# Attention slots in another order: values and denominators behind the scores, x turned at the slot's end

**Profile.** One profiled execution on the slowest core, in us unless ns is written; L12 is line 12 of the kernel. 1 busy time (PEld: TensorE's weight loads), 2 busy tenths in 40 slices (PEclk: granted clock), 3 DMA queues, 4 the chain that ended last, 5 costly groups with the idle time before them and its releaser, 6 DMA issues.

```text
span 735.4 us, 13472 instructions
## 1 busy us (share of the span) xinstructions
PE 721.2 (98%) x4154; PEld 415.0 (56%) x4182; DVE 573.6 (78%) x1235; ACT 488.4 (66%) x680; POOL 302.2 (41%) x341
## 2 busy tenths in 40 slices
PE   8999999999999999999999999999999999999997
PEld 7666767676766667676656444444444444444443
DVE  7889787878777777867776688878888888888874
ACT  3597555565655555564654787888778877788773
POOL 4767555555545555523555133223322333223300
PEclk9999999999999999999999999999999999999999
DMA  9876635353443535256195565655546554555452
GB/s 312 298 267 227 211 116 171 103 170 133 139 135 124 177 95 171 90 177 234 60 330 178 123 136 130 136 150 145 137 120 154 147 143 118 141 150 143 129 104 76
DMA packets 126654, 115.84 MB, mean 158 GB/s; under 512 B 87955, under 2 KB 88979, under 8 KB 126607
## 3 DMA queue, kind: packets, MB, share of 16 engines
q1 hardware_dynamic: 126319, 115.24, 53.4%
q10 hardware_dynamic: 288, 0.00, 0.0%
HBM read 71.70 MB, written 23.07 MB: 129 GB/s over the span
## 4 chain that ended last, share of the span: by engine, by line
PE 84%; DVE 5%; issue 4%; ACT 4%; POOL 2%; POOLq 0%; DVEq 0%; ACTq 0%
PE bank L888 13%; PE bank L874 12%; PE bank L712 12%; PE bank L872 12%; PE bank L783 12%; PE bank L689 4%; PE bank L692 4%; PE bank L763 4%; PE bank L727 4%; PE bank L767 3%; PE bank L679 2%; PE bank L750 2%; ACT hid L1090 1%; ACT gate L1083 1%; PE bank L731 1%
## 5 line engine op out<-in xcount | busy, mean ns | idle before, releaser
L874 PE MATMUL bank<-w_tern,xq_b 128*128 128x512 bf16 x512 | 194.0, 379 | 1.6 <-issue 0.8
L872 PE MATMUL bank<-w_tern,xq_b 128*128 128x512 bf16 x497 | 188.4, 379 | 2.2 <-DVE hid L1368 2.2
L989 ACT ACTIVATE probs<-bank 128x512 f32<-128x512 f32 x128 | 66.1, 603 | 99.9 <-PE bank L750 99.9
L888 PE MATMUL bank<-w_tern,hid_t 128*128 128x512 bf16 x499 | 128.1, 379 | 0.7
L1083 ACT ACTIVATE gate<-bank,s_gu 128x512 f32<-128x512 f32 x128 | 86.5, 678 | 54.0 <-PE bank L874 53.5
L1368 DVE TENSOR_TENSOR hid<-bank,gate 128x512 f32<-128x512 f32 x128 | 88.1, 688 | 38.1 <-ACT gate L1083 35.5
L575 POOL TENSOR_TENSOR ve<-mv,consts 128x1 f32<-128x1 f32 x32 | 6.1, 192 | 212.2 <-DVE mv L1243 212.2
L1371 DVE TENSOR_REDUCE hmax<-hid 128x1 f32<-128x512 f32 x128 | 87.8, 686 | 4.4
L872 PEld LDWEIGHTS bank<-w_tern,xq_b 128*128 128x128 bf16 x512 | 50.0, 98 | 69.3 <-issue 11.8
L1090 ACT ACTIVATE hid<-hid,consts,hq 128x1024 f32<-128x1024 f32 x62 | 76.6, 1235 | 13.8 <-DVE hq L1385 13.8
L1194 DVE TRANSPOSE_TENSOR_REDUCE part<-bank 128x16 f32<-128x512 f32 x128 | 80.2, 685 | 6.4 <-PE bank L731 6.4
(11 more groups left out here) (113 smaller groups left out, 1282.9 us busy)
## 6 DMA issues: line engine op xcount, KB each, us to landing
w_abs<-in_w_all SPq DMA_DIRECT2D x24, 512.0 KB, 5.3
w_raw<-in_w_all SPq DMA_DIRECT2D x24, 512.0 KB, 5.3
x_in<-in_x SPq DMA_DIRECT2D x32, 256.0 KB, 3.6
x_res<-in_x SPq DMA_DIRECT2D x32, 256.0 KB, 3.6
x_d<-x SPq DMA_DIRECT2D x32, 256.0 KB, 2.2
xl<-x_d SPq DMA_DIRECT2D x32, 256.0 KB, 2.7
x_b<-x_d SPq DMA_DIRECT2D x32, 256.0 KB, 3.2
out_y<-y_out SPq DMA_DIRECT2D x32, 256.0 KB, 2.0
```

Source lines behind the costliest of these rows:

```text
L872: nc.tensor.matmul(gates[:], xq_b[:, four, c, :], w_tern[:, unit_place(u), c, :], start=(c == 0), stop=(c == KC - 1))
L874: mm_ = nc.tensor.matmul(ups[:], xq_b[:, four, c, :], w_tern[:, unit_place(FU + u), c, :], start=(c == 0), stop=(c == KC - 1))
L888: mm_ = nc.tensor.matmul(YB[two][:], hid_t[:, four, quarter * KC + c, :], w_tern[:, unit_place(2 * FU + quarter), c, :], start=(quarter == ...
```

**Timings so far.**

| what | before |
|---|---|
| median of 3 runs | 736.4 us |
| the profiled execution: its own time, its span | 737.18 us, 735.4 us |
| TensorE busy | 721.2 us (98%), granted clock 0.998 |
| VectorE, ScalarE, GpSimd busy | 573.6, 488.4, 302.2 us |
| one slot, from one first Q matmul to the next | 239.80 to 251.62 us |

**Task.**

```python
# x (8,512,512) fp32, ctx_1024 (8,120,512); 16 heads of 32; inner size 2048
x = x + cross_attention(layernorm(x), ctx, ctx, mask)   # softmax(q k^T / sqrt(32) masked) v, then @ Wo + bo
x = x + ffn(layernorm(x))
# ffn: activations quantised per row to 8 bits, weights to -1, 0, 1 times their mean:
#   down(silu(gate(x)) * up(x))
```

**Patch.** In slots 5 to 31 TensorE's order becomes: scores, values and denominators of the slot before, the first half of the output projection, the turn of the maxima, the other half, the first product of Q, the subtraction of the maxima, the rest of Q, K and V, and at the end the turn of x (for s+6 in place of s+5; slot 5 also turns x 10 behind its scores). K and V go to the denominators' bank DEN, the turned maxima to PJ, and x to OX. VectorE reads the denominators directly behind the maxima, as a step of its own, and splits x as its last work of a slot; ScalarE copies the high part of x there too.

```diff
--- before.py
+++ after.py
@@ -734,13 +734,13 @@
 
             def turn_max(s):
                 pe.wait_ge(part_out, (s + 1) * (HG + 1))
-                if s >= 2:
+                if 2 <= s < 5:
                     pe.wait_ge(den_step, (s - 2) * 4 + 1)
                 elif s == 0:
                     pe.wait_ge(q_lo_out, 1)
-                if s == 8:
-                    pe.wait_ge(w_step, 1)
-                nc.tensor.transpose(DEN[:, 0:P], part[:].rearrange("p h r j -> p (h r j)"), ident[:])\
+                elif s == 5:
+                    pe.wait_ge(v_out, s + 2)
+                nc.tensor.transpose((DEN if s < 5 else PJ)[:, 0:P], part[:].rearrange("p h r j -> p (h r j)"), ident[:])\
                     .then_inc(max_turned, 1)
 
             def take_max(s):
@@ -755,6 +755,8 @@
                 four = s % 4
                 pe.wait_ge(v_out, s + 1)
                 pe.wait_ge(probs_out, s * HG + HG)
+                if s == 7:
+                    pe.wait_ge(w_step, 1)
                 if s > 0:
                     pe.wait_ge(den_step, s * 4)
                 else:
@@ -762,7 +764,11 @@
                 for hl in range(HG):
                     nc.tensor.matmul(PV[hl * DH:(hl + 1) * DH, :], v_sb[0:SK, four, hl * DH:(hl + 1) * DH],
                                      probs[0:SK, hl, :], start=True, stop=True, tile_position=(0, hl * DH))
-                pe.wait_ge(m_out, min(s + 2, NS))
+                if s < 4:
+                    pe.wait_ge(m_out, s + 2)
+                else:
+                    pe.wait_ge(m_out, s + 1)
+                    pe.wait_ge(v_out, min(s + 3, NS))
                 for hl in range(HG):
                     mm_ = nc.tensor.matmul(DEN[hl * DH:(hl + 1) * DH, :], ones[0:SK, 0:DH],
                                            probs[0:SK, hl, :], start=True, stop=True, tile_position=(0, hl * DH))
@@ -823,31 +829,33 @@
             def slot(s):
                 t = s - 5 if s < 31 else 27
                 head_scores(s)
-                if s + 5 < NS:
-                    if s == 5:
-                        pe.wait_ge(v_out, s + 2)
-                    turn_x(s + 5, PJ)
-                pe.wait_ge(v_out, min(s + 2, NS))
-                if s == 31:
-                    pe.wait_ge(x1_out, 27)
-                project_o(t, OX)
-                turn_max(s)
+                if s == 5:
+                    turn_x(10, OX)
                 value_product(s - 1)
                 if s + 5 < NS:
                     pe.wait_ge(xn_lo_out, s + 6)
+                else:
+                    pe.wait_ge(x1_out, t)
+                project_o(t, OX, 0, 6)
+                turn_max(s)
+                project_o(t, OX, 6)
                 if s < NS - 1:
+                    pe.wait_ge(m_out, s + 1)
                     project_q(s + 1, PJ, 0, 1)
                 take_max(s)
                 if s < NS - 1:
                     project_q(s + 1, PJ, 1, 3)
+                pe.wait_ge(den_step, (s - 1) * 4 + 1)
+                if s + 2 < NS:
+                    project_kv(s + 2, DEN)
                 if s == 7:
 
                     pe.wait_ge(w_abs_out, CHUNKS)
-                    pe.wait_ge(den_step, (s - 1) * 4 + 1)
-                    nc.tensor.matmul(DEN[:, 0:CHUNKS], ones[:], w_sums[:], start=True, stop=True).then_inc(w_sum, 1)
-                if s + 2 < NS:
-                    pe.wait_ge(x1_out, s - 4)
-                    project_kv(s + 2, OX)
+                    pe.wait_ge(den_step, s * 4)
+                    nc.tensor.matmul(PV[:, 0:CHUNKS], ones[:], w_sums[:], start=True, stop=True).then_inc(w_sum, 1)
+                if s + 6 < NS:
+                    pe.wait_ge(x1_out, t + 1)
+                    turn_x(s + 6, OX)
                 if s == 30:
                     pe.wait_ge(x1_out, 26)
                     project_o(26, OX)
@@ -1032,8 +1040,8 @@
             projected_k(1, PV)
 
             def slot(s):
-                if s >= 5 and s + 5 < NS:
-                    turned_x(s + 5, PJ)
+                if s == 5:
+                    turned_x(10, OX)
                 if s == 0:
                     projected_q(1, OX)
                     turned_x(4, PJ)
@@ -1069,7 +1077,9 @@
                 if 1 <= s < 4:
                     high_wo(s)
                 if 5 <= s < NS - 2:
-                    projected_k(s + 2, OX)
+                    projected_k(s + 2, DEN)
+                if 5 <= s < NS - 6:
+                    turned_x(s + 6, OX)
                 if s >= 29:
                     rounded(Lin(s - 29), s - 29, (s - 29) % 2)
                     cast_xq(Lin(s - 29), s - 29, (s - 29) % 2)
@@ -1199,7 +1209,7 @@
 
             def split_max(s):
                 dve.wait_ge(max_turned, s + 1)
-                nc.vector.tensor_reduce(m_all[:], DEN[:, 0:P].rearrange("p (q t) -> p t q", t=32),
+                nc.vector.tensor_reduce(m_all[:], (DEN if s < 5 else PJ)[:, 0:P].rearrange("p (q t) -> p t q", t=32),
                                         AX_X, ALU.max).then_inc(m_out, 1)
                 dve.wait_ge(m_out, s + 1)
                 nc.vector.tensor_reduce(m_hi[:], m_all[:].unsqueeze(2), AX_X, ALU.max).then_inc(m_hi_out, 1)
@@ -1210,12 +1220,12 @@
                 nc.vector.scalar_tensor_tensor(out=mm[:], in0=m_all[:], scalar=is_low[:], in1=m_hi[:].bitcast(F32),
                                                op0=ALU.mult, op1=ALU.subtract).then_inc(m_lo_out, 1)
 
-            def attention_out(s):
-
-
+            def denominators(s):
                 dve.wait_ge(pv_done, s + 1)
                 nc.vector.tensor_reduce(rden16[:], DEN[:].rearrange("p (j r) -> p j r", r=32), AX_X, ALU.max,
                                         apply_transpose=True).then_inc(den_step, 1)
+
+            def attention_out(s):
                 dve.wait_ge(den_step, s * 4 + 1)
                 nc.vector.reciprocal(rden16[:], rden16[:]).then_inc(den_step, 1)
                 dve.wait_ge(den_step, s * 4 + 2)
@@ -1317,7 +1327,7 @@
             def sum_weights():
 
                 dve.wait_ge(w_sum, 1)
-                nc.vector.tensor_reduce(w_mean[:], DEN[:, 0:CHUNKS].rearrange("p (w n) -> p w n", w=3),
+                nc.vector.tensor_reduce(w_mean[:], PV[:, 0:CHUNKS].rearrange("p (w n) -> p w n", w=3),
                                         AX_X, ALU.add).then_inc(w_step, 1)
                 dve.wait_ge(w_step, 1)
                 nc.vector.tensor_scalar(w_mean[:], w_mean[:], 1.0 / (F * D), Q_EPS, ALU.mult, ALU.max)\
@@ -1328,16 +1338,19 @@
             def slot(s):
                 if s == 31:
                     first_sum(26, OX)
+                if s == 5:
+                    split_x(10, OX)
                 maxima(s)
-                if s >= 5 and s + 5 < NS:
-                    split_x(s + 5, PJ)
+                if s >= 5:
+                    denominators(s - 1)
                 split_max(s)
                 if s < 5:
                     split_x(s + 5, PJ)
                     split_q(s + 1, OX)
+                    denominators(s - 1)
+                attention_out(s - 1)
                 if s >= 5:
                     first_sum(s - 5 if s < 31 else 27, OX)
-                attention_out(s - 1)
                 if s >= 28:
                     norm2(Lin(s - 28), s - 28)
                     dve.wait_ge(ln2_step, (s - 28) * 2 + 1)
@@ -1351,9 +1364,11 @@
                 if s == 7:
                     sum_weights()
                 if s + 2 < NS:
-                    where = OX if s >= 5 else PJ
+                    where = DEN if s >= 5 else PJ
                     split_k(s + 2, where)
                     value_bias(s + 2, where)
+                if 5 <= s < NS - 6:
+                    split_x(s + 6, OX)
 
             first_slot()
             for s in range(1, NS):
@@ -1398,6 +1413,7 @@
                     .then_inc(y_out_s, 1)
 
 
+            denominators(NS - 1)
             attention_out(NS - 1)
             hidden(Lin(0), 0, 0, OX)
             hidden(Lin(0), 1, 0)
```

**Estimate beforehand.** TensorE was taken to set the time in slots 5 to 30, at 11.82 us each; 21 slots at -0.05 us, five at -0.15 us and 1.6 us of waits gave about -3.4 us; predicted 733.2 us, range 729.5 to 738.5.

**After the run.** The edit hardly moved the run time (+0.22%).

| | before | changed |
|---|---|---|
| median, 10 runs each | 736.44 us (736.2 to 737.4) | 738.0 us (737.44 to 739.08) |
| ratio to before, 95% interval | | 1.0022 [1.0013, 1.0031] |
| span of the profiled execution | 735.4 us | 737.2 us |
| TensorE busy | 721.2 us | 719.0 us |
| slot 30's subtraction of the maxima begins | 369.91 us | 366.50 us |

The changed kernel is 0.22% slower. Its attention slots are shorter, and it is 3.1 us ahead at the last slot; 13 us further on it is 1.9 us behind. From there to the end the two run alike (the spans differ by 1.8 us). Some executions of either kernel already lose 0.84 us before 36 us, in a stretch from 25 to 31 us in which the granted clock falls; the two traces compared here both have it, so it cancels between them.

What follows compares the result with a forecast made beforehand.

Steps and rivals of the forecast that it cites:

- The switches of tile shape: In each attention slot, five changes of tile shape instead of six on TensorE, a change worth 0.1 to 0.2 us.
- The wait for the turned maxima: In the 21 slots that turn x, TensorE waits 0.1 to 0.4 us before turning the maxima, eating the saved switch.
- The copy and the split of x: ScalarE copy (0.60 us) and VectorE split (0.68 us) before the next maxima, ending about 2.0 us behind K and V.
- the 4.85 us I had added up: TensorE's time from the end of K and V through turn, scores, values, denominators and half the projection, less the change saved.
- The late slots: Five last slots: -0.15 us each, and 1.6 us of waits for the turned maxima gone, covered by values and denominators.
- The sum at the last slot: Attention slots: 21 at about -0.05 us each, five late ones at -0.15 us, 1.6 us of waits; about -3.4 us.
- The other side that I named: Loop from K and V over x's split and maxima to their turn: 11.98 us a slot, 739.5 us; slower 0.18.

Runs made afterwards that it cites:

- the second trace of the changed kernel: The changed kernel timed and traced once more with no edit: 738.11 us, ratio 1.0025 to the kernel before.

**Why the prediction was wrong.**

**The measured outcome and its cause.** The changed kernel took 738.0 us, against 736.4 us before and 733.2 us predicted. The reordered slots saved 3.1 us by the last of them. The feed-forward part behind them could not start earlier: the transposed load of its first input and the store of a residual sum stood in the DMA queue behind four weight loads of 512 KB, so TensorE waited 3.4 to 3.7 us, where it had waited 0.8 us. In that wait, or about 1 us behind it, its granted clock fell from 2.4 to 1.2 GHz. From the last slot's subtraction of the maxima to the first output projection behind it the changed kernel took 13.40 us, where it had been 8.42 us. Both halves were shown by runs. With the four weight loads issued behind the two short transfers the changed kernel took 733.56 us, and the kernel before with the same move 736.45 us: the saving of the slots, 2.9 us, reached the end. With the wait left in and filled with idle matmuls, so that the clock held, the changed kernel took 736.09 us, 2.0 us less than the 738.11 us without them on the same chip. The measured 738.0 us lies inside the range I gave, 729.5 to 738.5 us, but no mechanism that I had named brought it there.

**The switches of tile shape: right in size.** The forecast was that values and denominators (column tiles) directly behind the scores (row tiles) save one change of tile shape per slot, worth 0.1 to 0.2 us. Slots that turn x went from 11.83 to 11.68 us, 0.15 us less. By starts in the timeline, K and V with the turn of x take 2.29 us instead of 2.26, projection and turned maxima 3.02 instead of 3.09, and Q's first product 1.01 instead of 1.12. No run changes the number of switches alone, so that they are the cause is argued from these starts and not shown.

**The wait for the turned maxima: wrong in size.** I had expected the maxima ready 4.9 to 5.1 us behind the end of K and V, and TensorE to wait 0.1 to 0.4 us for them in each of 21 slots. They were ready at 4.63 us (260.23 - 255.60), and TensorE came at 5.03 us with no wait. The copy and the split of x ended where I had put them (1.96 us behind the end of K and V, forecast 2.0), and 2.5 and 0.2 us of maxima behind that make 4.7 us: the 0.2 to 0.4 us on top had no row behind them. TensorE came 0.2 us later than the 4.85 us I had added up, most of it in the turn of x, which took 0.53 us to the first score and not 0.41. The split of x did push the maxima back: they begin 1.35 us behind the start of the scores, not 1.27 us. That was 0.08 us, inside the slack. Slots 6 to 26 therefore gained 3.1 us together, not about 1 us.

**The late slots: right in kind, half in size.** The waits of 0.3 to 0.4 us for the maxima went away, and slots 27 to 30 take 11.23 instead of 11.54 us, 1.3 us in four. The forecast had 2.35 us for five late slots, 0.75 us of switches and 1.6 us of waits.

**Terms that were missing.** The first slot of the new form is 0.85 us longer than before (11.08 against 10.23 us). It carries two turns of x and the change from one order to the other, and waits 0.64 us for its maxima. The last slot is 0.34 us longer (12.05 against 11.71 us), with a wait of 0.62 us for the spread maxima. The sum at the last slot, -3.1 us, is near the -3.4 us forecast by luck: its terms were off by up to 2.1 us and made up for each other. (Taken from 736.4 us, -3.4 us gives 733.0 us; the 733.2 us that I predicted has another 0.2 us in it that no term explains.)

**The step that failed: the saving of the slots was taken for the saving of the kernel.** The sum ended at the last slot; what the hand-over to the feed-forward part would do when TensorE comes 3 us earlier was put at nothing, without a reason. It grew by 5.0 us, from 8.42 to 13.40 us. The row that contradicts it was in the profile before: TensorE stood 0.78 us idle ahead of the first gate matmul, marked "issue" and not put down to any engine, and the transposed load, issued at 377.05 us and 5.4 us under way, landed at about 382.5 us, 0.4 us ahead of that matmul. With that load issued 7 us earlier in the kernel before, the idle time was gone. An engine that comes 3 us earlier to a transfer that just made it waits 3 us. The transfer could not follow: some 4 MB had been issued ahead of it from 367.35 us on, the DMA engines moved 353 GB/s from 373.5 to 382 us, and the start of the weight loads had moved by 1.1 us only.

The Trainium skill, "DMA: Bandwidth & Descriptors", section "Queues, rings and completion order", states that on each DMA engine the descriptors of an issuing engine's row are consumed in ring order. The traces agree: the transposed load took 8.6 us with the weights ahead of it, and 3.6 us with them behind it.

**The other side that I named** was a loop from the split of x over the maxima to their turn, with 11.98 us a slot and 739.5 us (0.16 us in 21 slots are 3.4 us, so 739.8 us by its own terms). The time came out on that side for another reason; no such loop showed, the slots took 11.68 us.

**What to carry to other kernels.**

When a stage gets faster, look at the first thing that the next stage waits for, and at what is queued ahead of it: an idle time of a few tenths of a microsecond there, with a transfer that lands just then, is a wall for all that is saved before it. Short transfers that a hand-over needs go into the queue ahead of bulk loads with slack, all of them; moving one of the two here gave 0.9 us at most, moving the bulk behind both gave about 4.5 us (738.11 against 733.56 us, on two chips). And a new wait of TensorE can cost more than its length, since the clock behind it may be halved.

**What the runs showed of the hardware.**

- TensorE's granted clock fell to 1.2 GHz behind waits of 3.2 to 3.7 us, at times only after it had resumed at 2.4 GHz for about 1 us (381.69 to 382.7 us in the second trace of the changed kernel). The 128 x 512 bf16 matmuls then start 0.43 us apart, not 0.215 us. The Trainium skill, "TensorE: Matmul & The Clock Gate", section "Wait — 56ns, not 53.3ns?", states 426.7 and 215.7 ns for 512 columns at the two clocks, and the traces agree. Behind waits of 0.78 and 0.96 us it did not fall.
- The clock also fell early, in both kernels and not in every execution: in the profile before, the granted share is 0.65 from 25 to 28 us and 0.78 from 28 to 31 us, behind a stretch from 23 to 25 us in which TensorE was busy for 0.63 us. Five of the eight traces have this fall, and take 10.7 to 10.8 us from the first to the second subtraction of the maxima; the other three have such a stretch too (0.64 to 0.83 us busy) and no such fall, and take 9.9 us.
- 3.8 us of idle matmuls in a wait made a kernel 2.0 us faster (738.11 to 736.09 us).
- A transposed load of one tile took 3.4 and 3.6 us from issue to landing with the four weight loads issued behind it, and 8.6 us with them (2 MB) and 1 MB of other transfers issued in the 5 us ahead of it. Issued ahead of the weight loads but 1.4 us behind the first of 1 MB of other transfers it took 5.0 and 5.2 us. A store of 256 KB directly behind the four weight loads took 7.5 to 8.5 us, and 5.3 and 5.4 us without them.
